# Conditioning, norm, router and top-k of four token groups, run in turn among units of the first layer

## What was changed

One group at a time goes through conditioning, norm, router and top-k. Groups 0 and 1 go ahead of, or into, the first units; groups 2 and 3 start at units 3 and 12 of the layer's 32. The loads of the first layer come in the order group 0, group 1, weights, group 2, group 3 on one queue, the constants are one array, and a profile's vectors stand behind its matrices. Banks and buffers are shared out anew, so that the first split of the next layer's weights comes in the last four units, and the write of the pad rows (`routed_x`) behind it. GpSimd no longer adds the two feature halves for mean and variance, nor makes the low part of the normed tokens; TensorE sums the halves, with squares as the stationary operand for the variance, and VectorE makes the low part.

```diff
+        Z_BANK = [bank[i] for i in (0, 1, 4, 5, 6, 7, 6, 7)]
+        UP_BANK = [bank[i] for i in (2, 3, 6, 7, 6, 7, 6, 7)]
+        MEAN_BANK = [bank[i] for i in (0, 4, 6, 6)]
+        START = {2: 3, 3: FC + 4}
+        VAR_BANK = [bank[i] for i in (1, 5, 7, 7)]
+        ROUTER_BANK = [bank[i] for i in (6, 7, 6, 6)]
+        OFF_BANK = [bank[i] for i in (6, 7, 7, 7)]
+        z_hi, z_lo = ([h[:, 0, :], h[:, 1, :], w[:, 1, 0:GROUP], w[:, 1, GROUP:2 * GROUP]]
+                      for h, w in ((h_hi, w_hi), (h_lo, w_lo)))
...
             sp.dma_start(ids_sb[:, :], ids).then_inc(ids_in, 16)
-            for g in range(GROUPS):
+            def load_group(g):
                 sp.dma_start(X[:, :, cols(g)], xT[:, :, cols(g)]).then_inc(x_in[g], 16)
-            sp.wait_ge(ids_in, 16)
-            load_profiles(sp, 0)
+                if g == 0:
+                    sp.wait_ge(ids_in, 16)
+                for b in (2 * g, 2 * g + 1):
+                    prof = sp.value_load(ids_sb[0:1, b:b + 1], min_val=0, max_val=PROFILES - 1)
+                    sp.dma_start(cond_raw[:, b, :], cond_w[bass.ds(prof, 1), :, :].rearrange("a p n -> p (a n)")).then_inc(cond_in[g], 16)
...
+            load_group(0)
+            load_group(1)
             load_weights(w_l0, 0, True)
+            load_group(2)
+            load_group(3)
...
-            for dst, src in ((con, consts), (vec, vecs)):
-                act.dma_start(dst[:, :], src).then_inc(consts_in, 16)
-            act.dma_start(mask_raw[0:97, :], mask_w).then_inc(consts_in, 16)
-            act.dma_start(ic[:, :], iconsts).then_inc(consts_in, 16)
-            act.dma_start(type_sb[:, :], types).then_inc(consts_in, 16)
+            act.dma_start(con[:, :], consts).then_inc(consts_in, 16)
+            act.dma_start(mask_raw[0:97, :], mask_w).then_inc(mask_in, 16)
...
+            act.wait_ge(consts_in, N_CONSTS)
+            act.activation(rstd[:, 0:1], ones_w[:, 0:1], ACT.Sqrt)
+            act.activation(ident_r[:, :], ident, ACT.Copy).then_inc(ident_done, 1)
+            cond_hi(0)
+            z_relu(0)
+            cond_hi(1)
+            z_relu(1)
+            squares(0)
+            root(0)
+            split_hi(0, 0, 0)
+            normed(0)
+            squares(1)
+            root(1)
+            for q in range(1, QUARTERS):
+                split_hi(0, 0, q)
+            normed(1)
+            block_mask(0)
+            for g in range(GROUPS):
                 for u in range(FC):
                     hidden(g * FC + u, u, l0_ready, l0_hi)
-                    if u == 2:
+                    if g == 0 and u == 3:
+                        block_mask(1)
+                    for n, at in START.items():
+                        if FC * g + u == at - 2:
+                            cond_hi(n)
+                        if FC * g + u == at:
+                            z_relu(n)
+                        if FC * g + u == at + 2:
+                            squares(n)
+                        if FC * g + u == at + 3:
+                            root(n)
+                        if FC * g + u == at + 4:
+                            normed(n)
+                        if FC * g + u == at + 8:
+                            block_mask(n)
...
+                    if g == GROUPS - 1 and u >= UNITS:
+                        split_hi(W_SH, 1, u - UNITS)
...
+            def scaled(g):
+                dve.wait_ge(spread_ready, g + 1)
+                for b in (2 * g, 2 * g + 1):
+                    for c in range(DC):
+                        dve.scalar_tensor_tensor(Y[:, c, cols(b, SEQ)], Y[:, c, cols(b, SEQ)], bias(b, 3 + c), MEAN_BANK[g][:, half(b)],
+                                                 ALU.mult, ALU.mult).then_inc(normed_done, 1)
...
+            cond_lo(0)
+            z_low(0)
+            cond_lo(1)
+            residual(0)
+            z_low(1)
+            deviation(0)
+            residual(1)
+            inverse(0)
+            deviation(1)
+            scaled(0)
+            split_lo(0, 0, 0)
+            normed_lo(0)
             dve.wait_ge(consts_in, N_CONSTS)
...
-            with dve.Fori(1, GROUPS) as g:
+            likely_blocks(0)
+            inverse(1)
+            split_lo(0, 0, 1)
+            scaled(1)
+            normed_lo(1)
+            link(dve.memset(pad_rows[:, :, :], 0.0))
+            dve.tensor_copy(pad_rows[:, :, D].bitcast(I32), ic[:, 0:SUBS]).then_inc(pad_rows_done, 1)
+            for g in range(GROUPS):
                 for u in range(FC):
                     hidden(g * FC + u, u, l0_hi, l0_lo)
-                    if u == 1:
+                    if g == 0 and u == 2:
+                        likely_blocks(1)
+                    for n, at in START.items():
+                        if FC * g + u == at - 1:
+                            cond_lo(n)
+                        if FC * g + u == at:
+                            z_low(n)
+                        if FC * g + u == at + 1:
+                            residual(n)
+                        if FC * g + u == at + 2:
+                            deviation(n)
+                        if FC * g + u == at + 3:
+                            inverse(n)
+                        if FC * g + u == at + 4:
+                            scaled(n)
+                        if FC * g + u == at + 5:
+                            normed_lo(n)
+                        if FC * g + u == at + 7:
+                            likely_blocks(n)
...
-            for g in range(GROUPS):
-                pool.wait_ge(y_done, 2 * DC * (g + 1))
-                pool.wait_ge(cond_w_lo_done, BATCHES // 2)
-                pool.tensor_tensor(y_sum[:, cols(g)], Y[:, 0, cols(g)], Y[:, 1, cols(g)], ALU.add).then_inc(y_sum_done, 1)
-            for g in range(GROUPS):
-                pool.wait_ge(sq_done, g + 1)
-                pool.tensor_tensor(square_sum[:, cols(g)], square[:, g % 2, 0, :], square[:, g % 2, 1, :], ALU.add)\
-                    .then_inc(square_sum_done, 1)
             split_set(0, 0)
-            for g in range(GROUPS):
-                pool.wait_ge(xn_hi_done, g + 1)
-                pool.tensor_tensor(act_lo[:, :, cols(g)], Y[:, :, cols(g)], act_hi[:, :, cols(g)].bitcast(F32),
-                                   ALU.subtract).then_inc(xn_lo_done, 1)
+            split_set(1, 1)
...
+            def mean(g):
+                pe.wait_ge(y_done, 2 * DC * (g + 1))
...
-            for b in range(BATCHES + 2):
-                if b < BATCHES:
-                    cond_z(b)
-                if b >= 2:
-                    cond_y(b - 2)
-            pe.wait_ge(consts_in, N_CONSTS)
-            for g in range(GROUPS):
-                pe.wait_ge(y_done, DC * 2 * (g + 1))
-                pe.wait_ge(z_relu_done, BATCHES)
-                pe.wait_ge(y_sum_done, g + 1)
-                pe.matmul(bank[g][:, :], mean_w, y_sum[:, cols(g)], start=True, stop=True).then_inc(mean_ready, 1)
...
+                    last = pe.matmul(MEAN_BANK[g][:, :], mean_w, Y[:, c, cols(g)], start=(c == 0), stop=(c == DC - 1))
+                last.then_inc(mean_ready, 1)
...
+            def variance(g):
+                pe.wait_ge(sq_done, g + 1)
+                for i in range(GT):
+                    for c in range(DC):
+                        last = pe.matmul(VAR_BANK[g][:, i:i + 1], square[:, c, i * P:(i + 1) * P], mean_w[:, 0:1],
+                                         start=(c == 0), stop=(c == DC - 1))
...
+            cond_z(0)
+            cond_y(0)
+            cond_z(1)
+            mean(0)
+            cond_y(1)
+            variance(0)
+            mean(1)
+            spread(0)
+            router(0)
+            l0_up(0, 0)
+            variance(1)
+            l0_up(0, 1)
+            spread(1)
+            for u in range(2, RING):
                 l0_up(0, u)
-            pe.wait_ge(blocked_done, 1)
+            blocks_off(0)
+            pe.wait_ge(block_w_done, 2)
             for g in range(GROUPS):
-                blocks_off(g)
-            pe.wait_ge(block_w_done, 2)
-            pe.wait_ge(block_x_done, 1)
-            for u in range(FC):
-                if u >= RING:
-                    l0_up(0, u)
-                l0_mask(0, u)
-                if u >= 2:
-                    l0_down(0, u - 2, False)
-            with pe.Fori(1, GROUPS) as g:
+                pe.wait_ge(block_x_done, g + 1)
                 for u in range(FC):
-                    l0_up(g, u)
+                    if g or u >= RING:
+                        l0_up(g, u)
                     l0_mask(g, u)
-                    if u < 2:
+                    if u >= 2:
+                        l0_down(g, u - 2, g > 0)
+                    elif g:
                         l0_down(g - 1, FC - 2 + u, True)
-                    else:
-                        l0_down(g, u - 2, True)
+                    if g == 0 and u == 1:
+                        router(1)
+                    if g == 0 and u == 3:
+                        blocks_off(1)
```

(224 more changed lines are left out.)

165 lines of the change are left out of this document (40 added, 125 removed).

## What the kernel has to compute

```python
z = relu(einsum('bsh,bhk->bsk', hidden, Wd) + bd)          # Wd, Wu, ... chosen by the profile of the sequence
y = hidden + einsum('bsk,bkh->bsh', z, Wu) + bu
mu = mean(y, -1); var = mean(square(y - mu), -1)
x = (y - mu) * rsqrt(var + EPS) * g + b
prob = softmax(x @ router_w.T + router_b)                  # 16 blocks, the top 4 of each token are kept
_, idx = top_k(prob, 4)
h = relu(where(mask, x @ w1.T + b1, 0))                    # 1,024 hidden features, 64 in a block
x1 = hidden_in + h @ w2.T + b2
```

## Where the time went without the edit

| what | value |
|---|---|
| time, median of 3 runs | 1005.58 us (1004.99 to 1006.73) |
| profiled execution: own time, span | 1006.27 us, 1004.6 us |
| TensorE matmul busy | 909.0 us (90%) |
| VectorE, ScalarE, GpSimd busy | 579.3, 500.9, 272.8 us |
| granted clock of TensorE, mean | 0.963 |
| moved by DMA | 135.96 MB, mean 135 GB/s |

### One profiled run, no edit

How to read it: one execution, slowest core, us unless ns; L and a number is a source line. 1 busy time by engine, 2 the same in 40 slices (tenths; PEclk the granted TensorE clock), 3 DMA queues, 4 the chain that set the end, 5 groups by cost and what they waited for, 6 DMA issues and landing times.

```text
span 1004.6 us, 15992 instructions
## 1 busy us (share of the span) xinstructions
PE 909.0 (90%) x5950; PEld 828.4 (82%) x5950; DVE 579.3 (58%) x977; ACT 500.9 (50%) x879; POOL 272.8 (27%) x152
## 2 busy tenths in 40 slices
PE   0379999999999999999999999995499999999995
PEld 0368677788888888889999999994499999999995
DVE  2578433342223233323479888886388778788882
ACT  2352422232233223223455555541498888888882
POOL 1364030010001001001334555553313333333333
PEclk9996999999999999999999999997699999999998
DMA  7122977030004102001554555521788888888862
GB/s 217 65 75 87 253 238 201 1 105 0 0 1 144 55 0 62 23 0 46 163 165 137 182 169 170 178 69 43 233 246 232 228 235 237 235 235 241 230 181 32
DMA packets 56045, 135.96 MB, mean 135 GB/s; under 512 B 9491, under 2 KB 26515, under 8 KB 55988
## 3 DMA queue, kind: packets, MB, share of 16 engines
q1 hardware_dynamic: 42242, 105.69, 34.5%
q0 software_dynamic: 12800, 28.50, 11.9%
q10 hardware_dynamic: 946, 1.03, 0.4%
HBM read 105.40 MB, written 29.79 MB: 135 GB/s over the span
## 4 chain that ended last, share of the span: by engine, by line
PE 77%; DVE 13%; DMA 3%; ACT 2%; issue 2%; POOL 1%; SPq 1%; POOLq 0%; ACTq 0%; DVEq 0%
PE bank L1010 24%; PE bank L1012 23%; PE bank L1011 23%; DVE big L738 2%; DVE w_lo L547 2%; DVE h_lo L553 2%; DVE mix L738 2%; DMA cvec<-in_cond_v 2%; PE bank L1075 1%; PE bank L1329 1%; DVE w_lo L564 1%; DMA routed_x<-rows,small 1%; PE bank L1065 1%; ACT w_hi L348 1%; PE bank L1249 1%
## 5 line engine op out<-in xcount | busy, mean ns | idle before, releaser
L553 DVE SCALAR_TENSOR_TENSOR h_lo<-bank,h_hi 128x512 fp32r<-128x512 f32 x192 | 131.9, 689 | 253.9 <-ACT h_hi L353 253.6
L353 ACT ACTIVATE h_hi<-bank 128x512 fp32r<-128x512 f32 x192 | 114.3, 597 | 328.1 <-PE bank L1012 266.9
L1010 PE MATMUL bank<-act_hi,w_hi 128*128 (+2 forms) x528 | 181.2, 343 | 38.1 <-DVE w_lo L564 37.9
L939 POOL TENSOR_TENSOR w_lo<-raw,w_hi 128x1024 fp32r<-128x1024 f32 x42 | 104.5, 2498 | 406.9 <-ACT w_hi L348 406.8
L1010 PE MATMUL bank<-h_hi,w_hi 128*128 128x256 f32 (+1 forms) x528 | 184.9, 350 | 6.1 <-DVE h_lo L569 3.6
L348 ACT ACTIVATE w_hi<-raw 128x1024 fp32r<-128x1024 f32 x172 | 183.6, 1070 | 0.0
L547 DVE TENSOR_TENSOR w_lo<-raw,w_hi 128x1024 fp32r<-128x1024 f32 x130 | 159.9, 1231 | 37.1 <-ACT w_hi L348 35.6
L1012 PE MATMUL bank<-act_hi,w_lo 128*128 (+2 forms) x528 | 178.5, 338 | 0.0
L1011 PE MATMUL bank<-act_lo,w_hi 128*128 (+2 forms) x528 | 178.4, 338 | 0.0
L1011 PE MATMUL bank<-h_lo,w_hi 128*128 128x256 f32 (+1 forms) x528 | 177.7, 337 | 0.0
L1012 PE MATMUL bank<-h_hi,w_lo 128*128 128x256 f32 (+1 forms) x528 | 177.6, 336 | 0.0
(11 more groups left out here) (175 smaller groups left out, 1487.7 us busy)
## 6 DMA issues: line engine op xcount, KB each, us to landing
raw<-in_w_moe SPq DMA_DIRECT2D x92, 512.0 KB, 4.7
raw<-in_w_ex SPq DMA_DIRECT2D x64, 512.0 KB, 3.9
routed_x<-pad_rows POOLq DMA_DIRECT2D x2, 8385.0 KB, 39.9
raw<-in_w_sh SPq DMA_DIRECT2D x12, 512.0 KB, 4.5
big<-routed_x SPq DMA_DIRECT2D x22, 258.0 KB, 4.3
big<-in_moe_b SPq DMA_DIRECT2D x23, 128.0 KB, 4.7
big<-in_xT SPq DMA_DIRECT2D x4, 512.0 KB, 14.4
raw<-in_w_l SPq DMA_DIRECT2D x4, 512.0 KB, 15.5
```

Source lines behind the costliest of these rows:

```text
L353: act.activation(h_hi[:, u % RING, :], bank[u % RING][:, :], ACT.Relu).then_inc(hi, 1)
L553: dve.scalar_tensor_tensor(h_lo[:, u % RING, :], bank[u % RING][:, :], 0.0, h_hi[:, u % RING, :].bitcast(F32), ALU.max, ALU.subtract).then ...
L939: pool.tensor_tensor(w_lo[:, slot, c], raw[:, q, :], w_hi[:, slot, c].bitcast(F32), ALU.subtract)\
L1010: pe.matmul(out, a_hi, b_hi, start=start, stop=False, skip_group_check=True)
```

## Forecast, written ahead of the run

The prediction took TensorE to bound the kernel, except at its start, where a serial head delays it. Head gain 43 us, less 20 of returning work and 2 of bursts, nets about 21 us: 984 us, range 972 to 996.

## Timing with the edit

Faster: a run takes 0.63% less time than it did.

| | before | after |
|---|---|---|
| time, median of 12 runs | 1006.95 us (1004.34 to 1008.9) | 1000.79 us (997.16 to 1003.13) |
| ratio, 95% interval | | 0.9937 (0.9919 to 0.9954) |
| profiled execution: own time, span | 1006.27, 1004.6 us | 1001.88, 1000.0 us |
| TensorE matmul busy | 909.0 us | 917.3 us |
| first matmul, first `l0_mask`, last `l0_mask` | 37.9, 104.9, 192.6 us | 19.5, 61.7, 186.2 us |

A forecast was written before the change was run, and what follows sets the result against it.

The forecast's parts named there:

- TensorE starts near 19 us and the first unit near 46: Kernel start: only group 0 stands ahead of the first unit, so TensorE begins near 19 us, unit 0 near 46, not 91.8.
- The head gains 43 us: Before the layer: unit 0 starts near 46 us instead of 91.8, with 3 us taken back for group 1's spread; gain 43 us.
- About 20 us of work come back between the units: Between units: groups 2 and 3 bring about 9 us each; with the tail of group 1, about 20 us.
- The longer bursts on VectorE and ScalarE cost 2 us: Between `hidden` steps in the layer: longer bursts on VectorE and ScalarE should cost 2 us more.
- Inserted work runs at the full clock: Between units: the work of groups 2 and 3 was priced at about 9 us per group at the full clock.
- The gain reaches the end; the pad write has slack: Later stages: they keep TensorE busy, so the gain should reach the end; the pad write joins shared layers whose loads have slack.
- The strongest way to the other side, about 2 us lost in each of 20 units: Layer units: `hidden` waits behind in-order queues, and the later pad write delays a weight split; about 1,025 us; chance of slower 0.07.

## Afterwards

### Why the prediction was wrong

The main cause: the staging freed 43.2 us ahead of the first mask (the layer's first `l0_mask` matmul), as forecast, but the layer then grew by 36.8 us (87.7 to 124.5) instead of the forecast 22 (20 of work, 2 of waits), since TensorE idled 9.4 us more between its units and lost 6.0 us to the half clock, where before it lost none. So the kernel gained 6 us and not 21. Starting the same steps at other units, with ScalarE serving the finished group first, gave 989.87 us against 1000.79. Of that 7.7 us came in the layer; the other part, 4.0 us less ahead of the first mask, the edit doesn't explain.

- *TensorE starts near 19 us and the first unit near 46.* Right: 19.45 and 47.3 us.
- *The head gains 43 us.* The number is right: the first mask moved from 104.9 to 61.7 us. Of the 43.2 us, 22.7 are idle time, 17.0 work that only moved, and 3.5 the clock. That it hit so closely is in part luck: the clock loss had no term in the sum, and 9.7 us of it stand in this head. In the two later kernels where ScalarE serves the finished group first, one of them with other start units, the instructions ahead of the first mask are the same; there it was 4.9 and 5.0 us, and the first mask came at 57.7 and 57.6 us.
- *About 20 us of work come back between the units.* Right: 21.4 us. With mean, variance and router of two groups cut in half the layer's work fell by 5.4 us and its length by 3.9, so most of this part passes. Over head and layer together work did not shrink; it grew by 4.4 us (128.1 to 132.5), and TensorE now adds the two feature halves that GpSimd had added: the records of the mean went from 8 to 16, those of the variance from 32 to 64.
- *The longer bursts on VectorE and ScalarE cost 2 us.* This is the step that failed. Idle time in the layer grew by 9.4 us. The prediction gave the term one size for the whole layer, without following the order of the steps inside one unit. The longest wait, 4.7 us, was a chain of such steps: ScalarE made two copies for group 3 (1.90 us) before the high part of the finished group, for which VectorE stood still, and VectorE's top-k of 3.6 us then held TensorE's next step for the block mask. Taking that high part first cut the wait to 2.8 us, the layer by 4.4 us (124.5 to 120.1) and the kernel to 992.88 us.
- *Inserted work runs at the full clock.* Missed: a clock loss in the layer of 6.0 us, where before had none, which the sum had no term for. The granted clock stood at half, the 1.2 GHz level, in three stretches: at 72 to 78 and at 113 to 116 us behind waits (4.3 us of the loss), and at 64 to 68 us with TensorE busy all the while (1.7). The Trainium skill, page "TensorE: Matmul & The Clock Gate", section "What's actually happening", says that the gate follows how busy TensorE has lately been. The traces agree in part. In the kernel with other start units and 5.9 us less idle time in the layer, no clock was lost behind the waits that were left. But its remaining loss of 3.4 us, like the 1.7 us here, fell where TensorE was busy, and there the measurement decides.
- *The gain reaches the end; the pad write has slack.* Nearly: 6.4 us at the last mask, 4.6 in the two profiled spans, 6 in the medians, and no wait on the moved write.
- *The strongest way to the other side, about 2 us lost in each of 20 units.* The mechanism was real, but sat in a few places: four waits (4.7, 2.6, 1.7 and 1.2 us) hold 10.2 of the layer's 10.8 us of idle time.
- *The range, 972 to 996 us.* Missed by 4.8 us: 9.4 + 6.0 + 21.4 = 36.8 us came back, not 22. Even the quicker six of the twelve runs, 997.2 to 999.7 us, lie above it. With 2 us of waits and no clock loss the sum, with the measured head and work, would have been near 987.

The two parts of the change need each other. With the loads regrouped alone the kernel took 1002.06 us against 1005.76, since VectorE's splits of all groups, the 7.2 us spread and the 13.8 us router stayed in the head. With the staging and the old load order it took 1010.15 us, slower than before, since TensorE's first matmul came at 33.1 us instead of 19.5. What stays open: how much of the layer's clock loss each wait causes, why the clock falls to half where TensorE is busy, and why the head's clock loss differs between executions; none was isolated.

### What to carry to other kernels

When a serial head is spread among the units of a dense stage, price what comes back as carefully as what is freed: the work on the bounding engine moves and does not vanish, and here half of the head's gain was that. Then walk each engine's queue through the few units where a group step meets the hand-over of a finished group (`x1` here), and put first what another engine stands still for; that one reordering was worth about 5 us, the choice of units about 3 more. The busy shares did not warn of it: in the 25 us around the longest wait VectorE was busy for 14.02 us and ScalarE for 7.25.

### What the runs showed of the hardware

The granted clock stayed low here while TensorE was busy throughout, and it differed between executions of the same instructions. Windows of TensorE after the change, with the half clock from 44 to about 57 us without a gap:

```profile
42.00:44.00 2.00, 0.16 (x2) 1.00 0.00 0
44.00:46.00 2.00, 2.00 (x11) 0.50 0.26 45
...
54.00:56.00 2.00, 2.00 (x6) 0.50 0.00 0
56.00:58.00 2.00, 2.00 (x11) 0.59 0.43 78
```

The same instructions, in the kernel where ScalarE takes the high part of the finished group first, are back at the full clock (2.4 GHz) by 50 us:

```profile
42.00:44.00 2.00, 1.58 (x8) 0.63 0.11 14
...
48.00:50.00 2.00, 2.00 (x13) 0.66 0.02 4
50.00:52.00 2.00, 2.00 (x13) 1.00 0.00 0
```

The first of these windows also holds 1.4 us more work, begun earlier. Ahead of the first mask the clock loss is 5.0 us in this execution and 9.7 in the other, and the first mask stands at 57.6 us instead of 61.7. That distance of 4.1 us is about that between the two clusters of the full change's run times, 997.2 to 999.7 and 1001.9 to 1003.1 us.
